# Conv tanh, masked B·C product and scaled inter-chunk product placed in PSUM

**Profile.** How to read it: one execution, slowest core, us unless ns; L and a number is a source line. 1 busy time by engine, 2 the same in 40 slices (tenths; PEclk the granted TensorE clock), 3 DMA queues, 4 the chain that set the end, 5 groups by cost and what they waited for, 6 DMA issues and landing times.

```text
span 1083.6 us, 17554 instructions
## 1 busy us (share of the span) xinstructions
PE 1028.7 (95%) x5576; PEld 835.3 (77%) x5576; DVE 910.6 (84%) x1347; ACT 674.8 (62%) x1269; POOL 813.4 (75%) x685
## 2 busy tenths in 40 slices
PE   5889999999999999999999999999999879999893
PEld 4668888888888888888888888888888657777573
DVE  6878888878788888888887978888888998888997
ACT  3766665756575657666675666666655537887543
POOL 5268877787687868786868687688774966999776
PEclk9999999999999999999999999999999999999998
DMA  6142324332433244333323232523232411212112
GB/s 243 59 117 80 97 59 127 85 82 69 118 88 78 80 116 106 82 80 113 98 69 116 69 109 58 136 74 102 60 88 60 111 59 40 77 59 78 59 40 78
DMA packets 114075, 95.36 MB, mean 88 GB/s; under 512 B 5312, under 2 KB 95552, under 8 KB 112960
## 3 DMA queue, kind: packets, MB, share of 16 engines
q1 hardware_dynamic: 113984, 94.24, 31.4%
HBM read 91.60 MB, written 2.62 MB: 87 GB/s over the span
## 4 chain that ended last, share of the span: by engine, by line
PE 83%; DVE 7%; POOL 6%; issue 2%; ACT 1%; DMA 0%; SPq 0%; DVEq 0%; POOLq 0%; ACTq 0%
PE pair L485 18%; PE pair L487 18%; PE pair L486 17%; PE pair L601 6%; PE pair L676 5%; PE pair L609 5%; PE pair L677 4%; PE pair L618 4%; PE pair L585 2%; DVE acc L1195 1%; PE pair L581 1%; DVE d_acc L1465 1%; POOL ln_rs L999 1%; DVE ln_st L1162 1%; PE pair L695 1%
## 5 line engine op out<-in xcount | busy, mean ns | idle before, releaser
L485 PE MATMUL pair<-xT_hi,w_hi 128*128 128x512 f32 x640 | 255.7, 400 | 2.0 <-DVE gate L1206 2.0
L1195 DVE SCALAR_TENSOR_TENSOR acc<-pair,par,acc 128x511 f32<-128x511 f32 (+2 forms) x288 | 215.0, 747 | 44.4 <-ACT acc L776 37.6
L487 PE MATMUL pair<-xT_hi,w_lo 128*128 128x512 f32 x640 | 250.1, 391 | 0.0
L486 PE MATMUL pair<-xT_lo,w_hi 128*128 128x512 f32 x640 | 249.0, 389 | 0.0
L809 ACT ACTIVATE cumb<-cumb,tab 128x128 f32<-128x128 f32 x512 | 156.0, 391 | 0.0
L1068 POOL TENSOR_TENSOR zbuf<-ybuf,gate 128x512 f32<-128x512 f32 x64 | 83.0, 1297 | 89.1 <-DVE ybuf L1354 89.1
L487 PEld LDWEIGHTS pair<-xT_hi,w_lo 128*128 128x128 f32 x640 | 120.1, 188 | 26.4
L485 PEld LDWEIGHTS pair<-xT_hi,w_hi 128*128 128x128 f32 x640 | 120.3, 188 | 25.6 <-issue 2.8
L486 PEld LDWEIGHTS pair<-xT_lo,w_hi 128*128 128x128 f32 x640 | 120.5, 188 | 23.5
L1082 POOL TENSOR_TENSOR z_lo<-zbuf,z_hi 128x512 fp32r<-128x512 f32 x64 | 83.0, 1297 | 64.2 <-ACT z_hi L885 64.1
L787 ACT ACTIVATE th<-acc 128x512 f32<-128x512 f32 x96 | 59.9, 624 | 108.3 <-DVE acc L1195 106.4
(11 more groups left out here) (150 smaller groups left out, 2330.6 us busy)
## 6 DMA issues: line engine op xcount, KB each, us to landing
cumb<-cum_dram SPq DMA_DIRECT2D x64, 512.0 KB, 5.6
w_raw<-in_win SPq DMA_DIRECT2D x72, 256.0 KB, 3.1
ecum<-ecum_dram SPq DMA_DIRECT2D x96, 128.0 KB, 3.5
wo_raw<-in_wo SPq DMA_DIRECT2D x8, 1024.0 KB, 9.5
f_q<-in_gu_q SPq DMA_DIRECT2D x14, 512.0 KB, 3.5
f_q<-in_dn_q SPq DMA_DIRECT2D x14, 256.0 KB, 2.6
oacc<-in_x SPq DMA_DIRECT2D x8, 256.0 KB, 5.4
xin<-in_x SPq DMA_DIRECT2D x8, 256.0 KB, 4.1
```

The source lines that it names most:

```text
L485: nc.tensor.matmul(o, l_hi, r_hi, start=first, stop=False)
L486: nc.tensor.matmul(o, l_hi, r_lo, start=False, stop=False)
L487: return nc.tensor.matmul(o, l_lo, r_hi, start=False, stop=final)
L1195: last = nc.vector.scalar_tensor_tensor(out=acc[:, k % 2, d:L], in0=bank[BANKS[n]][:, 0:L - d], scalar=par[:, u // NB, p0 + TAPS - 1 - d:p ...
```

**Old kernel.**

| | before |
|---|---|
| median of 3 runs | 1088.41 us |
| the profiled execution | 1085.38 us |
| its span | 1083.6 us |
| TensorE busy | 1028.7 us (95%) |
| VectorE busy | 910.6 us (84%) |
| ScalarE busy | 674.8 us (62%) |
| GpSimd busy | 813.4 us (75%) |
| TensorE in the chain that ended last | 83% |
| VectorE, GpSimd in that chain | 7%, 6% |

**Task.**

```python
proj = einsum('bld,pd->blp', hidden_states, in_proj_w)      # B=2, L=512, D_MODEL=512
gate, hbc, dt = split(proj)                                 # H=64 heads of P=64, G=8 groups, N=128
for k in range(4):                                          # causal conv over time
    conv = conv + pad[:, k:k + L, :] * conv_weight[:, k]
x, Bm, Cm = split(silu(conv))
def step(state, inp):                                       # scan over the L tokens
    state = state * dA_t + dtx_t * B_t
    y_t = einsum('bhpn,bhn->bhp', state, C_t)
y = scan(step) + x * D
yn = y * rsqrt(mean(y * y per group) + EPS) * norm_weight * silu(gate)
out = einsum('bli,di->bld', yn, out_proj_w)
```

**Patch.** The tanh of a conv tile is written into the PSUM bank that its projection came in, in place of the SBUF buffer `th`, and the product that follows reads it there. So `wait_tile_read` waits for that product (`xc_done`) for conv tiles too, where it waited for the last tap (`taps`), and ScalarE's tanh no longer waits for the product of the tile before. The mask's result `smask` lies in the first 128 columns of `B_YD`, with a wait for the last read of that bank. The scaled inter-chunk product is written back into `B_YO`, in place of `ecum`, and TensorE waits for the addition that reads it.

```diff
--- before.py
+++ after.py
@@ -128,7 +128,6 @@
 
         cumb = sb("cumb", [P, 2, HG, Q], F32, mix)
         ecum = sb("ecum", [P, 2, CT, Q], F32, mix)
-        smask = sb("smask", [P, Q], F32, mix)
         btok = sb("btok", [P, NS], F32, mix)
         xdt = sb("xdt", [P, HG, HD], F32, mix)
         xw = sb("xw", [P, HG, HD], F32, mix)
@@ -162,6 +161,7 @@
         pair = [ctx.enter_context(nc.psum_tensor(f"pair{i}", [P, 2 * DM], F32)) for i in range(4)]
         bank = [pair[i // 2][:, i % 2 * DM:(i % 2 + 1) * DM] for i in range(8)]
         B_OP, B_XT, B_S, B_YD, B_YO = bank[3:8]
+        smask = B_YD[:, 0:Q]
 
 
         s_x = [sem(f"s_x{t}") for t in range(NT)]
@@ -279,10 +279,7 @@
 
         def wait_tile_read(eng, n, u):
 
-            if TILES[n][0]:
-                wait(eng, taps, u * NCONV + tiles_up_to(n + 1, True))
-            else:
-                wait(eng, xc_done, u * NTILE + n + 1)
+            wait(eng, xc_done, u * NTILE + n + 1)
 
         def cumb_loads(u, c):
 
@@ -604,7 +601,7 @@
                     nd = u * (NC - 1) + c
                     if c > 0:
                         pe.wait_ge(h_done, nd)
-                        wait(pe, t1_done, nd - 1)
+                        wait(pe, y_done, nd - 1)
                         for k in range(CT):
                             last = nc.tensor.matmul(B_YO[:, k * Q:(k + 1) * Q],
                                                     hst[:, 2 * k:2 * k + 2, :].rearrange("p h d -> p (h d)"),
@@ -783,8 +780,7 @@
             def second_pass(n, u):
                 if TILES[n][0]:
                     act.wait_ge(taps, u * NCONV + tiles_up_to(n + 1, True))
-                    wait(act, xc_done, u * NTILE + n)
-                    nc.scalar.activation(th[:], acc[:, TILES[n][1] % 2, :], ACT.Tanh, scale=0.5).then_inc(th_done, 1)
+                    nc.scalar.activation(bank[BANKS[n]][:], acc[:, TILES[n][1] % 2, :], ACT.Tanh, scale=0.5).then_inc(th_done, 1)
 
             def split_wo(g, k):
 
@@ -1213,7 +1209,7 @@
                     wait(dve, dx_done, (u - 1) * NC)
                     wait(dve, yd_done, (u - 1) * NC)
                     wait(dve, yo_done, (u - 1) * (NC - 1))
-                    nc.vector.scalar_tensor_tensor(out=xc[:, b, k, :], in0=th[:], scalar=1.0, in1=acc[:, k % 2, :],
+                    nc.vector.scalar_tensor_tensor(out=xc[:, b, k, :], in0=bank[BANKS[n]][:], scalar=1.0, in1=acc[:, k % 2, :],
                                                    op0=ALU.add, op1=ALU.mult).then_inc(xc_done, 1)
 
             def slot(tiles, b, u, before_last=None):
@@ -1319,7 +1315,8 @@
                 nd = u * (NC - 1) + c
                 dve.wait_ge(st_done, q + 1)
                 wait(dve, dh_done, nd)
-                nc.vector.tensor_tensor(smask[:], B_S[:, 0:Q], mask4, ALU.mult).then_inc(sm_done, 1)
+                wait(dve, yl_done, q)
+                nc.vector.tensor_tensor(smask, B_S[:, 0:Q], mask4, ALU.mult).then_inc(sm_done, 1)
                 nc.vector.tensor_copy(btok[:], B_S[:, Q:2 * Q]).then_inc(bt_done, 1)
                 dve.wait_ge(xt_done, q + 1)
                 wait(dve, yd_done, q)
@@ -1329,7 +1326,7 @@
                                         ).then_inc(xdt_done, 1)
                 dve.wait_ge(e_done, q + 1)
                 dve.wait_ge(sm_done, q + 1)
-                nc.vector.tensor_tensor(cumb[:, c % 2, :, :], cumb[:, c % 2, :, :], smask[:].unsqueeze(1).broadcast_to([P, HG, Q]), ALU.mult
+                nc.vector.tensor_tensor(cumb[:, c % 2, :, :], cumb[:, c % 2, :, :], smask.unsqueeze(1).broadcast_to([P, HG, Q]), ALU.mult
                                         ).then_inc(m_done, 1)
 
             matrix(0, 0, 0, 0)
@@ -1347,11 +1344,11 @@
                     if c > 0:
                         dve.wait_ge(yo_done, nd)
                         dve.wait_ge(s_ecum[c % 2], ecum_loads(u, c) * 32)
-                        nc.vector.tensor_tensor(ecum[:, c % 2, :, :], B_YO[:].rearrange("p (k i) -> p k i", k=CT),
-                                                ecum[:, c % 2, :, :], ALU.mult).then_inc(t1_done, 1)
+                        yo = B_YO[:].rearrange("p (k i) -> p k i", k=CT)
+                        nc.vector.tensor_tensor(yo, yo, ecum[:, c % 2, :, :], ALU.mult).then_inc(t1_done, 1)
                         dve.wait_ge(yl_done, q + 1)
                         dve.wait_ge(t1_done, nd)
-                        nc.vector.tensor_tensor(ybuf[:], ybuf[:], ecum[:, c % 2, :, :], ALU.add).then_inc(y_done, 1)
+                        nc.vector.tensor_tensor(ybuf[:], ybuf[:], yo, ALU.add).then_inc(y_done, 1)
                     if c < NC - 1:
                         dve.wait_ge(dh_done, nd + 1)
                         hflat = hst[:].rearrange("p h d -> p (h d)")
```

**After the run.** The edit cost 0.55% of the run time.

The changed kernel takes 1094.56 us (median of 5 runs, 1092.78 to 1095.03) against 1087.88 us before (median of 5 runs, 1085.79 to 1090.95): ratio 1.0055, 95% interval 1.0034 to 1.0077. It is 6.7 us slower by the medians and 6.0 by the ratio; 1088.0 was predicted, with a range to 1092 and a chance of 0.24 for a kernel slower by over 0.3%.

What follows compares the result with a forecast made beforehand. TensorE's instruction count, left unchanged, was taken to bound the kernel from 120 to 838 us, so only the two ends counted. Opening +3 us and last unit -3.5 us sum to -0.5 us: 1088.0 us, range 1085 to 1092.

Steps and rivals of the forecast that it cites:

- The steady part: From 120 to 838 us only TensorE's instruction count matters, unchanged; VectorE's savings there lie nearly all off the path.
- these two terms: VectorE's savings: 33 us from 96 conv tile products at 0.35 us each, another 25 us from masking 1,024 columns.
- The opening: Start of the kernel: projection banks are free only after tanh and product, not after the taps; +3 us.
- The 1 us for GpSimd: Opening: GpSimd's first weight and skip operations overlap the masking less and give some 1 us back.
- The 4.1 us for the waits: Opening: about 2.6 us from the fourth projection's wait, about 1.5 us more from the projections of tiles 4 and 8.
- unfavourable case of 1093 us: Opening waits chain, TensorE restarts at lower clock, last unit gives nothing; chance of slower by over 0.3%: 0.24.
- two things that would have to come together: Opening waits chaining up to the first chunk with a lower-clock restart, and no last-unit gain because VectorE's other operations fill it.
- How the waits chain: Opening: decay transposes stand behind the fourth projection and VectorE waits for them, moving the chain by about 2.6 us.
- The last unit: End of the units: GpSimd's overlap with masking costs nothing; four steps give 0.6 to 0.9 us each, conv tail 0.5: -3.5 us.
- The sum: Whole kernel: opening +3 us and last unit -3.5 us make -0.5 us, no change beyond the noise.

**Why the prediction was wrong.**

The main cause of the 6.7 us is the opening, the stretch up to the second chunk of the first unit. With the tanh kept in the projection's bank, a bank is free only after the conv tile's product, and four projections of the first unit wait for it (7.9 us of TensorE idle in total, part of it with the lower clock behind it); the second chunk's product starts at 81.27 us in place of 74.15. With that wait alone put into the kernel before, and every operand where it was, the kernel took 1096.4 us against 1087.3 (ratio 1.0082, 1.0058 to 1.0107). With the first unit alone put back to the old scheme, the changed kernel took 1086.2 us (0.9981, 0.9963 to 0.9998). So the other 15 units hold none of the loss.

**The steady part: right.** The prediction held that from 120 to 838 us only TensorE's own work counts and that VectorE's savings there are worth next to nothing. VectorE and GpSimd lost 45 and 86 us of busy time over the kernel, TensorE stayed without idle time from 120 to 480 us and from 480 to 820, and nothing was gained there. The single durations were nearly right as well: 1030 to 688 ns for the conv tile's product (684 forecast), 1541 to 1212 ns for the masking (1150 forecast). VectorE's busy time fell by 45 us, not by the 58 that these two terms were to give: they gave 54, and other operations grew.

**The opening: waits right, size wrong, and this is the step that failed first.** The prediction put it at +3 us: 2.6 for the fourth projection's wait, 1.5 for the later ones, less 1 for GpSimd. Measured it is +7.0 us, from the input's transposes at 17.6 us to the start of the second chunk's product (56.6 us before, 63.6 after). The 1 us for GpSimd was near: the second chunk's product follows the first after 8.43 us in place of 9.76. The 4.1 us for the waits were near as well where TensorE kept its clock (4.6 us, below). What was missing is the clock: the waits were priced as if TensorE ran on at full speed behind them. Behind waits of 2.54 and 3.26 us matmuls stood 0.43 us apart instead of 0.23, and the granted clock of the stretch from 34 to 60 us fell from 1.00 to 0.80. With unused matmuls in these two waits, and nothing else changed, the clock stayed at 1.00, the opening shrank from 63.6 to 59.8 us and the kernel took 1089.7 us in place of 1094.6. So in these profiles 3.8 us of the 7.0 are the lower clock and 3.2 us the waits less GpSimd's 1.3, near the 3 that were forecast. The clock's share is not a constant: with the wait alone put into the kernel before, the same four waits left the granted clock of that stretch at 0.93, the first chunk's product came 6.2 us later, against 4.6 us later with the waits filled (both counted from the input's transposes and set beside the kernel before). So the clock's share there is put at about 1.6 us, an estimate from the two timelines. The prediction did name a restart at the lower clock, but only in its unfavourable case of 1093 us, as one of two things that would have to come together, and its range ended at 1092; it belonged in the sum. The Trainium skill, in "TensorE: Matmul & The Clock Gate", section "What's actually happening", says that the throttled state is the default and that activity releases it. The trace agrees: the granted clock was 0.80 in the stretch with the waits and 1.00 with them filled.

**How the waits chain: mostly right.** The prediction put most of the cost on the wait ahead of the fourth projection, because the transposes of the decay tables stand behind it, and less on the later tiles. With the first conv tile alone put back, the opening took 58.6 us, so 5.0 of the 7.0 us come from the one wait ahead of the fourth projection, the lower clock's share in it included. VectorE waits for those transposes (5.22 us without work on VectorE from 37.1 to 42.4 us).

**The last unit: right on what gets faster, wrong on what it is worth; this step failed too.** GpSimd's first partial sum of squares fell from 1.71 to 0.73 us beside the masking, as forecast. The prediction turned this into 0.6 to 0.9 us in each of four steps and 0.5 just ahead, 3.5 in all. From the second chunk's product to the last sum of squares the units took 2.4 us less (808.0 to 805.7): 0.35 ahead of the last unit and 2.0 in it. The hand-over, from that sum to the first matmul of the feed-forward part, took 1.1 us more (5.1 to 6.3), so 1.2 us are left of the gain.

From one masking to the next the four steps (the fourth ends with the last sum of squares) took 9.39, 10.26, 10.27 and 11.29 us before and 9.59, 9.91, 9.14 and 10.56 after: the first lost 0.2 us, the others gained 0.35, 1.1 and 0.7. VectorE is the limit there: after the change its timeline marks no idle time from the first masking to the last. Its rows show what took the gain back in the early steps. Below are the second step after the change (start us, us, engine, line, operation), then the third masking and the last, GpSimd's partial sum beside the last, and TensorE's wait for the last sum:

```profile
857.31 1.21 DVE L1329 TENSOR_TENSOR cumb<-cumb,pair 128x1024 f32<-128x1024 f32 x1
858.44 0.68 DVE L1409 TENSOR_TENSOR xT_lo<-pair,xT_hi 128x512 fp32r<-128x512 f32 x1
859.04 1.41 DVE L1169 TENSOR_SCALAR xin<-oacc,ln_mv,ln_rs 128x512 f32<-128x512 f32 x1
860.37 0.74 DVE L1310 SCALAR_TENSOR_TENSOR oacc<-pair,rms,oacc 128x512 f32<-128x512 f32 x1
861.03 0.86 DVE L1389 SCALAR_TENSOR_TENSOR oacc<-oacc,ln_rs,xin 128x512 f32<-128x512 f32 x1
...
867.22 1.21 DVE L1329 TENSOR_TENSOR cumb<-cumb,pair 128x1024 f32<-128x1024 f32 x1
...
876.19 0.73 POOL L1069 TENSOR_TENSOR ysq<-ysq 128x256 f32<-128x256 f32 x1
876.36 1.21 DVE L1329 TENSOR_TENSOR cumb<-cumb,pair 128x1024 f32<-128x1024 f32 x1
...
886.92 0.59 PE L553 MATMUL pair<-con,ysq 128*128 128x1 f32 x2 [3.73 <-POOL ysq L1072]
```

and the same before:

```profile
850.34 1.74 DVE L1332 TENSOR_TENSOR cumb<-cumb,smask 128x1024 f32<-128x1024 f32 x1
...
852.60 0.53 DVE L1173 TENSOR_SCALAR xin<-oacc,ln_mv,ln_rs 128x512 f32<-128x512 f32 x1
...
853.72 1.28 DVE L1392 SCALAR_TENSOR_TENSOR oacc<-oacc,ln_rs,xin 128x512 f32<-128x512 f32 x1
...
870.87 1.75 DVE L1332 TENSOR_TENSOR cumb<-cumb,smask 128x1024 f32<-128x1024 f32 x1
...
882.16 0.38 PE L556 MATMUL pair<-con,ysq 128*128 128x1 f32 x2 [0.83 <-POOL ysq L1076]
```

The normalization (`xin`) takes 1.26 and 1.41 us in the first two steps where it took 0.53, and 0.65 and 0.64 in the last two; the last of VectorE's rows shown fell from 1.28 to 0.86. In the two steps with the long normalization GpSimd's own product `xw` began within 0.1 us of it, in the other two GpSimd had begun 0.7 us earlier. So the contention moved to operations behind the masking, most where the gain is missing; this is read from the timelines and was not tested by a run of its own.

The hand-over grew with the lower clock. In eight profiles it takes 5.1 us where the granted clock in it is 1.00, 5.4 to 5.9 at 0.70 and 0.71, and 6.3 to 6.7 at 0.54 to 0.59; the changed kernel has 0.59. TensorE waits 3.73 us for the last sum of squares where it waited 0.83, but the length of that wait does not decide it alone: in the kernel before with the bank's wait alone changed, TensorE waited 2.29 us there and the clock was 0.71 too. With matmuls put into the wait, and the first unit put back, the hand-over took 5.1 us with them and 5.4 without, and the two times have the same ratio to before (0.9981), so this share is read from the timelines and not shown by a time.

The Trainium skill, in "SBUF — State Buffer", section "Who interferes with whom", says that a VectorE instruction with two SBUF inputs contends with a GpSimd instruction that reads SBUF, and one with at most one SBUF input does not, outside two-port modes. The trace agrees: with the mask in PSUM GpSimd's partial sum takes 0.73 us beside the masking, and the conv tile's product takes 688 ns in place of 1030. The normalization reads one large input and grew all the same; by that rule it would have to run in a two-port mode, which no row shows.

**The sum.** Opening +7.0, units -2.4, hand-over +1.1: +5.8 before rounding, to be set beside 6.7 by the medians and 6.0 by the ratio (3.7 to 8.4 by the interval). Against the forecast of +3 and -3.5 the opening is off by 4.0 us and the end by 2.3 (1.1 in the units, 1.1 in the hand-over). The profiled executions differ by 9.6 us, of which 3.7 lie in the feed-forward part; eight profiles show that part at 196.3 to 200.1 us over the same code, and 25 executions of the kernel before range from 1085.01 to 1091.79 us, so that number is not given to the change. It stays open whether some of it follows from the lower clock ahead of it: the two profiles with full clock in the hand-over have the shortest feed-forward parts (196.3 and 196.7).

**What to carry to other kernels.**

When data is kept longer in a rotating buffer, list each place where the next writer waits, in the prologue first of all: a rotation that has slack in the steady state has none while the pipeline fills. Where TensorE waits, price the matmuls behind the wait at both clock levels; here the lower clock cost 3.8 us on top of 3.2 us of waiting, and about 1.6 us in a profile of another kernel with the same waits. And an engine that gets faster off the critical path is worth only what the next limit leaves: 45 us of VectorE and 86 us of GpSimd were worth 1 to 2 us, seen once the opening was put back.

**What the runs showed of the hardware that was not expected.**

- An idle time of 2.54 us was followed first by six matmuls at 0.23 us and only then by matmuls at 0.43 us; after 3.26 us the matmuls were slow from the first. With the same wait rule in the kernel before, no matmul was slow behind 2.57 us, and behind 3.26 us two ran at full clock before the slow ones. With the same waits filled by unused matmuls all ran at 0.23 us.
- The same idle time need not have the same outcome. Ahead of the first chunk TensorE waited about 1.9 us in four kernels with the old opening; in two of them (the mask alone in PSUM, the first unit put back) the four transposes behind it took 1.06 us, in the kernel before and with matmuls added at the end 0.60. The opening was 57.0 and 56.9 us in the first two, 56.6 and 55.5 in the others.
- ScalarE's tanh took 590 ns into PSUM and 624 ns into SBUF, 96 times each: writing to the bank that TensorE had just left was no dearer.
